# A masked-attention graph layer on one core: adjacency loaded as bf16 by GpSimd's DMAs, a faint bias in place of empty-row flags

**Trace summary.** One profiled execution on the slowest core, in us unless ns is written; L12 is line 12 of the kernel. 1 busy time (PEld: TensorE's weight loads), 2 busy tenths in 40 slices (PEclk: granted clock), 3 DMA queues, 4 the chain that ended last, 5 costly groups with the idle time before them and its releaser, 6 DMA issues.

```text
span 225.5 us, 3109 instructions
## 1 busy us (share of the span) xinstructions
PE 164.3 (73%) x844; PEld 91.3 (40%) x844; DVE 176.6 (78%) x579; ACT 93.5 (41%) x329; POOL 32.4 (14%) x33
## 2 busy tenths in 40 slices
PE   0297800269999979999984699999469977989300
PEld 0286700125655646544433644444254434433200
DVE  0999998599999763399999027999917889999662
ACT  2145781699700020174810005392123691446470
POOL 1335200000000017000009500000660003000000
PEclk9999965559999996999999659999955999799755
DMA  6799999999999999999999999999996002000101
GB/s 197 237 421 421 430 420 421 421 421 421 418 423 416 424 420 423 418 418 423 423 421 420 421 420 421 426 421 421 420 412 280 1 1 83 13 0 0 49 1 52
DMA packets 11234, 71.64 MB, mean 318 GB/s; under 512 B 1488, under 2 KB 1872, under 8 KB 3152
## 3 DMA queue, kind: packets, MB, share of 16 engines
q1 hardware_dynamic: 11216, 71.44, 77.2%
HBM read 69.34 MB, written 2.10 MB: 317 GB/s over the span
## 4 chain that ended last, share of the span: by engine, by line
PE 51%; DVE 30%; ACT 6%; POOL 6%; issue 3%; DMA 2%; DVEq 0%; ACTq 0%
PE acc_wide L1043 39%; DVE masks L779 7%; POOL E L528 6%; DVE raw L623 4%; PE Z L544 4%; PE Z L539 3%; DVE masks L616 3%; PE misc L1053 2%; PE acc_slim L1043 2%; DVE masks L643 2%; DMA xs<-in_x_dram 2%; DVE y L386 2%; DVE raw L674 1%; DVE masks L609 1%; DVE xs L368 1%
## 5 line engine op out<-in xcount | busy, mean ns | idle before, releaser
L779 DVE TENSOR_SCALAR masks<-raw,w_bf 128x1024 bf16<-128x1024 int32 (+1 forms) x160 | 93.6, 642 | 22.2 <-PE acc_wide L1043 21.9
L1043 PE MATMUL acc_wide<-masks,split 128*128 128x512 bf16 x384 | 91.9, 397 | 7.2 <-DVE masks L779 5.8
L1043 PEld LDWEIGHTS acc_wide<-masks,split 128*128 128x128 f16 x384 | 38.6, 104 | 52.7 <-issue 11.1
L1043 PE MATMUL acc_slim<-masks,split 128*128 128x512 bf16 x128 | 31.5, 407 | 2.8 <-DVE masks L779 2.8
L528 POOL TENSOR_SCALAR E<-accS 1x512 bf16<-1x512 f32 (+1 forms) x8 | 21.1, 2644 | 83.4 <-ACT accS L480 83.4
L484 ACT ACTIVATE E<-Z,s_rden 128x128 f32<-128x128 f32 x32 | 9.0, 375 | 43.0 <-DVE s_rden L376 43.0
L1043 PEld LDWEIGHTS acc_slim<-masks,split 128*128 128x128 f16 x128 | 12.7, 104 | 21.0 <-DVE masks L779 5.5
L488 ACT ACTIVATE E<-y 128x127 f32<-128x127 f32 x44 | 13.0, 296 | 7.3 <-DVE y L386 7.3
L544 PE MATMUL Z<-mean_parts,E 1*128 1x128 bf16 x96 | 9.4, 259 | 8.5 <-POOL E L528 8.5
L539 PE MATMUL Z<-wa,accS 128*128 128x128 f32 x64 | 11.8, 334 | 1.8 <-ACT accS L480 1.8
L539 PEld LDWEIGHTS Z<-wa,accS 128*128 128x128 f32 x64 | 10.2, 235 | 4.4 <-ACT accS L480 3.2
(11 more groups left out here) (142 smaller groups left out, 170.7 us busy)
## 6 DMA issues: line engine op xcount, KB each, us to landing
raw<-in_adj_t_dram SPq DMA_DIRECT2D x63, 1024.0 KB, 14.4
xs<-in_x_dram SPq DMA_DIRECT2D x4, 512.0 KB, 5.2
out_dram<-xs SPq DMA_DIRECT2D x3, 512.0 KB, 15.4
raw<-in_adj_t_dram SPq DMA_DIRECT2D x2, 512.0 KB, 15.8
out_dram<-xs SPq DMA_DIRECT2D x1, 256.0 KB, 2.0
out_dram<-xs SPq DMA_DIRECT2D x2, 128.0 KB, 2.2
wa<-in_w_att_dram SPq DMA_DIRECT2D x1, 64.0 KB, 4.4
masks<-in_w_gcn_dram SPq DMA_DIRECT2D x1, 63.0 KB
```

The source lines that it names most:

```text
L779: ins = eng.tensor_scalar(out=mask[:, s % MASKS, h, j, :], in0=rawv[:, s, h, j, :], scalar1=0.0, scalar2=w_bf[:, b:b + 1], op0=ALU.is_gt, ...
L1043: ins = nc.tensor.matmul(banks[h], part[:, b, :], m, start=(part is hi and b == 0), stop=(part is lo and b == NB - 1))
```

**Timings so far.**

- time, median of three runs: 227.07 us
- span of the profiled execution: 225.5 us
- PE / DVE / ACT / POOL busy: 164.3 / 176.6 / 93.5 / 32.4 us
- chain that ended last: PE 51%, DVE 30%, ACT 6%, POOL 6% of the span
- bytes read from HBM: 69.34 MB

**Reference program.**

```python
h0  = relu(layernorm(x))
h_in = logmap0(proj(expmap0([0, logmap0(h0)[:, 1:] @ W_gcn])))   # row by row
h   = h_in @ W_att
e   = h @ a[:128] + (h @ a[128:]).T
att = softmax(where(adj > 0, e, -9e15), axis=1)      # 4096 x 4096
h_prime = att @ h
emb = proj(elu(h_prime))
out = x + expmap0(sigmoid(logmap0(emb)))
```

**Modification.**

- The slots hold bf16 instead of int32, so there are 32 of them in the same memory, and the loads are issued by GpSimd as DMAs that convert int32 to bf16. The first sixteen are issued two at a time between GpSimd's squarings of `z`, the others as the borrowed slots and the masked tiles come free.
- The masks are computed from bf16.
- The flags, the three-part mean and their matmuls are gone. In their place ScalarE adds a bias column `faint` (the sum of all rows of `H`, times 2^-88) to every column of `accS`; where a row has ones it vanishes beside them, where it has none the division leaves the mean.
- The sum over `H` is taken with the ones column as stationary operand and 512 columns of `H` moving, eight matmuls in the tiles 5 to 12 of the first chunk, and four small matmuls after tile 14 turn the row into a column.
- Three loops over chunks (VectorE, ScalarE, TensorE) are written out, as is that of the loads; a range limit is 100 instead of 125.

```diff
-SLOTS = WT
+SLOTS = 2 * WT
+HSUM_FIRST = 5
+EMPTY_WEIGHT = 2.0 ** -88
-        raw = sb("raw", [P, SLOTS, TILE], i32)
+        raw = sb("raw", [P, SLOTS, TILE], bf16)
...
@@ sync: all loads of the adjacency removed
-            def load(tile, s):
-                eng.dma_start(raw[:, s, :], adj_t[tile]).then_inc(raw_in[s], 16)
...
@@ gpsimd
+            def load(tile):
+                s = tile % SLOTS
+                if tile < TILES - 1:
+                    eng.dma_start(raw[:, s, :], adj_t[tile]).then_inc(raw_in[s], 16)
+                else:
+                    for h in range(2):
+                        eng.dma_start(raw[:, s, h * HT:(h + 1) * HT], halves[tile, h]).then_inc(last_in[h], 16)
             for u in range(QN):
                 B = slice(u * QB, (u + 1) * QB)
+                for tile in (2 * u, 2 * u + 1):
+                    load(tile)
                 eng.wait_ge(z_done, u + 1)
                 eng.tensor_tensor(sqz[:, B, :], z[:, B, :], z[:, B, :], op=ALU.mult).then_inc(sqz_done, 1)
...
-            for c in range(CHUNKS - 1):
-                tail_flags(eng, WIDE_B if c < WIDE_N else SLIM_B, c)
+            for tile in range(WT, SLOTS - 12):
+                load(tile)
+            eng.wait_ge(tp_done, QN)
+            eng.wait_ge(roots_ready, 1)
+            for tile in range(SLOTS - 12, SLOTS - 4):
+                load(tile)
+            eng.wait_ge(sqH_done, QN)
+            for tile in range(SLOTS - 4, SLOTS):
+                load(tile)
+            for tile in range(SLOTS, TILES):
+                eng.wait_ge(masked, tile - SLOTS + 1)
+                load(tile)
...
@@ tail_scalar
-                step(eng.activation(accS[:, I], acc_src[:, I], ACT.Copy))
+                step(eng.activation(accS[:, I], acc_src[:, I], ACT.Identity, bias=faint[:, :]))
@@ tail_tensor
-                    nc.tensor.matmul(Z_block(n, b), accS[:, b * P:(b + 1) * P], wa[:, :],
-                                     start=(b == blocks[0]), stop=False)
-                eng.wait_ge(tail_flag, c * 2 + (extra * 2 + h + 1))
-                for q, b in enumerate(blocks):
-                    for i in range(3):
-                        last = nc.tensor.matmul(Z_block(n, b), flags(n, h)[:, q * P:(q + 1) * P], mean_parts[:, i, :],
-                                                start=False, stop=(b == blocks[-1] and i == 2))
+                    last = nc.tensor.matmul(Z_block(n, b), accS[:, b * P:(b + 1) * P], wa[:, :],
+                                            start=(b == blocks[0]), stop=(b == blocks[-1]))
@@ tensor, first chunk
-                for b in (2 * k, 2 * k + 1):
-                    ins = nc.tensor.matmul(misc[:, 300:301], H[:, b, :], inv_n[:, :],
-                                           start=(b == 0), stop=(b == NB - 1))
-            ins.then_inc(hsum_done, 1)
-            eng.wait_ge(hmean_done, 1)
-            nc.tensor.matmul(misc[0:1, 384:384 + P], hmean[:, :], wa[:, :], start=True, stop=True).then_inc(mrow_mm, 1)
+                g = k - HSUM_FIRST
+                if 0 <= g < QN:
+                    eng.wait_ge(H_scaled, (g + 1) * QB)
+                    ins = nc.tensor.matmul(misc[0:1, :], ones_col[:, :],
+                                           H[:, g * QB:(g + 1) * QB, :].rearrange("p b d -> p (b d)"),
+                                           start=(g == 0), stop=(g == QN - 1))
...
+                if g == QN + 1:
+                    eng.wait_ge(hrow_copied, 1)
+                    for q in range(QB):
+                        ins = nc.tensor.matmul(misc[:, 0:1], hrow[:, q * P:(q + 1) * P], ones_col[0:1, :],
+                                               start=(q == 0), stop=(q == QB - 1))
+                    ins.then_inc(hcol_done, 1)
```

More of the change, by code:

```diff
@@ L53 @@
 SHIFT = 60.0
-RANGE_LIMIT = 125.0
+RANGE_LIMIT = 100.0
 SPLIT_SCALE = 512.0
+EMPTY_WEIGHT = 2.0 ** -88
 V = {n: i + 1 for i, n in enumerate(
@@ L113, in raw_f32 @@
             return raw[:, first:first + slots, :].rearrange("p s n -> p (s n)").bitcast(f32)
-        z = raw_f32(SLOTS - 6, 2).rearrange("p (b d) -> p b d", d=D)
-        sqz = raw_f32(SLOTS - 4, 2).rearrange("p (b d) -> p b d", d=D)
-        sqH = raw_f32(SLOTS - 2, 2).rearrange("p (b d) -> p b d", d=D)
+        z = raw_f32(SLOTS - 12, 4).rearrange("p (b d) -> p b d", d=D)
+        sqz = raw_f32(SLOTS - 8, 4).rearrange("p (b d) -> p b d", d=D)
+        sqH = raw_f32(SLOTS - 4, 4).rearrange("p (b d) -> p b d", d=D)
         zT = split[:, :, :, :].rearrange("p a b d -> p (a b d)").bitcast(f32).rearrange("p (b d) -> p b d", d=D)
@@ L125, in build @@
         sq, sig = E, y
-        mean_rest = y[0:1, 0:3, :]
-        empty = E[0:1, :, :].rearrange("o b d -> o (b d)").bitcast(bf16)
+        hrow = y[0:1, 0:4, :].rearrange("o b d -> o (b d)")
         ident = sb("ident", [P, P], f32)
@@ L136, in build @@
         ones_row = prep(P)[0:1, :]
-        inv_n = sb("inv_n", [P, 1], f32)
-        hmean = sb("hmean", [P, 1], f32)
-        mean_parts = sb("mean_parts", [1, 3, P], bf16)
+        ones_col = sb("ones_col", [P, 1], f32)
+        faint = sb("faint", [P, 1], f32)
         stats = prep(NB * 6).rearrange("p (b n) -> p b n", n=6)
@@ L161, in build @@
         sp_s = sb("sp_s", [P, 2, WIDE_B], f32)
[L163 to L166, removed]
+        rawG = raw[:, 0, :].bitcast(i32)
+        eG = raw_f32(2, 2)[:, 0:HT].rearrange("p (j i) -> p j i", j=2)
+        fillG = raw_f32(4, 2)[:, 0:HT]
+        mixG = raw_f32(6, 2)
         pG = mixG[:, 0:HALF].rearrange("p (b j) -> p b j", b=SLIM_B)
@@ L170, in build @@
         hG = mixG[:, 3 * HALF:3 * HALF + D]
-        sG = raw_f32(8, 8).rearrange("p (b j) -> p b j", b=SLIM_B)
+        sG = raw_f32(16, 16).rearrange("p (b j) -> p b j", b=SLIM_B)
         tG = sb("tG", [P, 2], f32)
@@ L231, in build @@
         hsum_done = sem("hsum_done")
[L232 to L235, removed]
+        hrow_copied = sem("hrow_copied")
+        hcol_done = sem("hcol_done")
+        faint_done = sem("faint_done")
         tail_dve = sem("tail_dve")
@@ L238, in build @@
         tail_mm = sem("tail_mm")
-        tail_flag = sem("tail_flag")
         g_raw = sem("g_raw")
@@ L277, in store @@
                 eng.dma_start(out_blocks[:, B, :], xs[:, B, :]).then_inc(stored, 16)
[L279 to L299, removed]
             for c in range(WIDE_N):
@@ L336, in Z_block @@
             return Z[:, b // (n // 2), b % (n // 2), :]
-        def flags(n, h):
-            return empty[:, h * n * P:h * n * P + n * P // 2]
         def tail_vector(eng, stages, n, block0, c, extra=0):
@@ L521, in tail_scalar @@
             step(eng.activation(s["en"], s["root2"], ACT.Exp, scale=HALF_ROOT))
[L523 to L529, removed]
         def tail_tensor(eng, n, c, extra=0):
@@ L556, in _ @@
             eng.memset(ones_row[:, :], 1.0).then_inc(const_done, 1)
-            eng.memset(inv_n[:, :], 1.0 / N).then_inc(const_done, 1)
+            eng.memset(ones_col[:, :], 1.0).then_inc(const_done, 1)
+            def load(tile):
[5 more added lines that the diff above has]
+                        eng.dma_start(raw[:, s, h * HT:(h + 1) * HT], halves[tile, h]).then_inc(last_in[h], 16)
             for u in range(QN):
                 B = slice(u * QB, (u + 1) * QB)
+                for tile in (2 * u, 2 * u + 1):
+                    load(tile)
                 eng.wait_ge(z_done, u + 1)
@@ L792, in _ @@
                 mask_tile(k, 16, k if k >= MASKS else None, (2 * k, 2 * k + 1))
-            with eng.Fori(1, WIDE_N) as m:
+            for m in range(1, WIDE_N):
                 for k in range(WT):
-                    mask_tile(k, m * 16 + 16, m * WT + k, (2 * k, 2 * k + 1))
+                    t = m * WT + k
+                    mask_tile(t % SLOTS, 16 * (t // SLOTS + 1), t, (2 * k, 2 * k + 1))
                     if k in WIDE_STAGES:
@@ L801, in _ @@
                     t = WIDE_N * WT + i * ST + k
-                    mask_tile(i * ST + k, 16 * (WIDE_N + 1) if t < TILES - 1 else None, t,
+                    mask_tile(t % SLOTS, 16 * (t // SLOTS + 1) if t < TILES - 1 else None, t,
                               tuple(range(4 * k, 4 * k + 4)))
@@ L807, in _ @@
                         tail_vector(eng, SLIM_STAGES[i][k], SLIM_B, WIDE_N * WIDE_B, WIDE_N)
-            tail_flags(eng, SLIM_B, CHUNKS - 1)
             tail_vector(eng, [8], SLIM_B, WIDE_N * WIDE_B, WIDE_N)
@@ L953, in _ @@
             eng.wait_ge(hsum_done, 1)
-            eng.activation(hmean[:, :], misc[:, 300:301], ACT.Copy).then_inc(hmean_done, 1)
-            eng.wait_ge(mrow_mm, 1)
-            eng.activation(mean_rest[:, 0, :], misc[0:1, 384:384 + P], ACT.Copy).then_inc(mrow_copied, 1)
+            eng.activation(hrow, misc[0:1, :], ACT.Copy).then_inc(hrow_copied, 1)
+            eng.wait_ge(hcol_done, 1)
+            eng.activation(faint[:, :], misc[:, 0:1], ACT.Copy, scale=EMPTY_WEIGHT).then_inc(faint_done, 1)
+            eng.wait_ge(faint_done, 1)
```

(20 more changed lines are left out.)

**Forecast.** From about 47 us to 207 us TensorE was taken to set the pace, helped at the end by VectorE. The terms summed as 227 - 18 - 3 - 5 + 1 = 202 us, range 195 to 226 us.

**Outcome.** Change in run time: +2.2%.

The changed kernel took 233.1 us (median of six runs) against 226.35 us (median of six of the kernel before). The ratio is 1.022, 95% interval 1.016 to 1.028: the change made the kernel slower, by 1.6 to 2.8%. The ratio leaves out three runs of the changed kernel that count as slow (more than 1.5% above its fastest run; the median of the other three is 231.59 us), which is why it is smaller than the ratio of the medians. The profiled execution has a span of 230.5 us against 225.5 us.

A forecast was written before the change was run, and what follows sets the result against it.

The forecast's parts named there:

- I add 1 us, since two tiles now compete with the loads of x.: First stage, before the first mask matmul: two tile loads competing with the loads of x were to cost 1 us more.
- The flags, 17.9 us: TensorE's path: removing flag matmuls, 9.4 us busy, and the 8.5 us wait for GpSimd's flags was to save 17.9 us.
- the slow restart of fifteen tiles, 2.8 us: Fifteen tiles after TensorE's long wait took 28.89 instead of 26.07 us; most of those 2.8 us were to come back.
- The row sum costs about what it did.: Sum over `H` on TensorE: the new f32 matmuls were to cost about what the old column sums did.
- bf16 masks give back about 5 us in the slim chunks.: Slim chunks, about 34 instead of 28 us for sixteen tiles: bf16 masks were to give back about 5 of 6 us.
- The strongest way to a slower kernel, a conversion that reads slowly.: Tile loads: converting at only 300 GB/s would end them at 228 us, kernel about 248 us; slower had chance 0.29 overall.
- The sum.: Whole kernel: savings of 18, 3 and 5 us and 1 us added, from 227 us, were to give 202 us.

**Why the prediction was wrong.**

The main cause of the slowdown is that moving the tile loads to GpSimd's queue let them run beside the small load of `W_gcn` that they had stood behind. Of its 127 rows of 508 B, which took 3.0 us before, 89 then moved one every 0.31 us, 28.8 us for the whole load; the end of the last x load came behind them, and the first mask matmul slipped from 47.3 to 74.0 us. With `W_gcn` issued as loads of 112 and 15 rows and nothing else altered, the kernel took 205.65 us instead of 233.1 us (spans of the profiled executions: 204.0 and 230.5 us). With ten unconverted tile loads of the old kernel moved to GpSimd's queue, the same waits arose and the kernel took 248.33 us instead of 226.06 us; the rows sped up from 12 in 4 us to 24 in 0.55 us when the last of the ten tiles was in.

The 0.31 us per row fits one tile packet between two rows: by estimate, a DMA engine that reads a sixteenth of 421 GB/s takes 8 KB / 26.3 GB/s = 0.31 us for a tile row of 8 KB. That all the rows went through a single engine is inferred: from that pace, from the rhythm of their starts (every nine rows eight steps of 0.33 to 0.34 us and one of 0.04 us, as one engine's share of a tile has eight rows and one 4 B packet), and from the sixteenth of x behind them. The trace does not name the engine of a packet. The Trainium skill says the same in "DMA: Bandwidth & Descriptors", section "Why a DMA increments its semaphore by 16 and not by 1": a load from SyncE is spread over the largest number of engines up to 16 that divides its outer size, and it names 127 partitions as a case of one; by that rule 112 rows take 16 engines and 15 rows 15, which agrees with the 205.65 us. The same page of the Trainium skill, in "SWDGE vs HWDGE vs iDMA", says that each engine takes its queues in turn; the 13 rows in 4 us agree.

Point by point:

- **"I add 1 us, since two tiles now compete with the loads of x."** This step failed: the stage grew by 26.7 us. The competition was taken as one for bandwidth, where 2 MB more cost little. It was one for turns: this load of 63 KB in rows of 508 B got one small row for each large packet of the other queue (13 rows in 4 us), as long as that queue had work. In the old kernel all loads shared one queue, x and `W_gcn` stood first in it, and the rows passed in 3.0 us.
- **The flags, 17.9 us, and the slow restart of fifteen tiles, 2.8 us.** Right. With the loads left on SyncE and the masks left at int32, the kernel took 208.95 us against 226.95 us, 18.0 us less, after paying 3.7 us for the dearer row sum below: about 21.7 us where 20.7 us were forecast.
- **The row sum costs about what it did.** Mis-sized. A tile with one of the eight new matmuls takes 2.78 us instead of 1.74, and the turn into a column 1.0 us: 8 x 1.04 + 1.0 = 9.3 us, against 16 x 0.35 = 5.6 us for the old column sums. That is 3.7 us more.
- **bf16 masks give back about 5 us in the slim chunks.** Right in kind and place, 3.3 us in size between the kernel with int32 loads on SyncE (208.95 us) and that with `W_gcn` split (205.65 us); from the first slim tile to the end of the last they took 38.8 and 35.2 us. The 0.64 us that the prediction took for 1024 elements is a mean over two shapes. By shape, before and after:

```profile
L779 DVE TENSOR_SCALAR masks<-raw,w_bf 128x1024 bf16<-128x1024 int32 x96 | 67.1, 750 | 22.2 <-PE acc_wide L1043 21.9
L779 DVE TENSOR_SCALAR masks<-raw,w_bf 128x512 bf16<-128x512 int32 x64 | 26.5, 480 | 0.0
...
L736 DVE TENSOR_SCALAR masks<-raw,w_bf 128x1024 bf16<-128x1024 bf16 x96 | 41.8, 481 | 32.9 <-PE acc_wide L1001 32.9
L736 DVE TENSOR_SCALAR masks<-raw,w_bf 128x512 bf16<-128x512 bf16 x64 | 17.8, 347 | 0.0
```

  512 elements more cost 270 ns from int32 and 134 ns from bf16, so the rate doubled. Some 210 ns of each mask, the same from either type, did not shrink.
- **The strongest way to a slower kernel, a conversion that reads slowly.** It did not happen: the loads read 428 GB/s while converting, against 421 GB/s before. The kernel became slower in another way, for which the prediction had only the 1 us above.
- **The sum.** From the first mask matmul to the end the changed kernel takes 230.5 - 74.0 = 156.5 us against 178.2 us before, 21.7 us less where 26 were forecast. With the first stage unhurt, 205.65 us is 3.7 us above the forecast 202 us. That this equals the row sum's 3.7 us is partly luck: the masks gave 1.7 us less than forecast, and against that the flags and the restart gave about 1 us more and the 1 us added for the first stage was not needed.

**What to carry to other kernels.**

When bulk loads move to another queue, look for what stood ahead of them in the old one: order in a queue was protecting it. A small load in many short rows whose count, like 127, does not divide evenly is the one to look at first. Two remedies came out close together here: splitting it into parts that divide (205.65 us) and holding the bulk until the small loads have landed (207.58 us). And price the parts of a combined change apart: of the 21.3 us that the change was worth once `W_gcn` was split, 18.0 us came without the new loads, and so without the risk.

**What the hardware showed that was not expected.**

- A load of 63 KB in rows of 508 B took 3.0 us alone and 38.5 us beside a queue that was always full (with the fourth x load issued ahead of it). In the changed kernel it took 28.8 us: 38 of its rows passed quickly, before that queue was full, the others at 13 in 4 us. When GpSimd's loads waited for it, TensorE's wait for it was 2.4 us.
- SyncE itself was held: issuing the fourth x load, which followed the rows, took 13.6 us in the changed kernel and 4.0 us before.
- Loads that convert int32 to bf16 read as fast as plain ones, 428 against 421 GB/s.
- Issuing a tile load takes GpSimd 0.53 us in most cases, but about 1.15 us where VectorE makes masks back to back, as the timeline of GpSimd in the changed kernel shows:

```profile
74.16 1.15 POOL L516 DMA_DIRECT2D raw<-in_adj_t_dram  x1 [8.39 <-DVE masks L736]
...
83.14 0.53 POOL L516 DMA_DIRECT2D raw<-in_adj_t_dram  x1 [1.20 <-DVE masks L736]
```

  Even so the loads kept 214 GB/s, since they are issued long before they are needed. Whether VectorE's masks are the reason was not tried.
